# Four waits and places changed in an eight-core audio tower kernel, with identity products in five more pauses

### What does this kernel compute?

```python
h = _L0_tok_ref(x, L0_tok_w)                          # pooling
h = h + _L0_attn_ref(_layernorm(h), ...)              # 6 heads, softmax over 1024 keys
h = h + _L0_ffn_ref(_layernorm(h), ...)               # 8 routed + 1 shared gated experts (silu)
h = h + _L1_attn_ref(_layernorm(h), ...)              # (q k^T / sqrt(d)) * M, M = 0.99 ** (i - j) for i >= j
h = h + _L1_ffn_ref(_layernorm(h), ...)               # 3 routed + 1 shared gated experts (silu)
h = h + _L2_attn_ref(_layernorm(h), ...)              # 12 centres, then a dense 768-wide gelu layer and a norm
h = h + _L2_ffn_ref(_layernorm(h), ...)               # 8 experts, gelu, weights from a two-layer router, norm
h = h + _L3_attn_ref(_layernorm(h), ...)              # 12 heads in integer arithmetic, log2 softmax
h = h + _L3_ffn_ref(_layernorm(h), ...)               # 8 experts, gelu, 768 wide, top 2 of a softmax router
```

### Which lines change?

Four waits or places: GpSimd's low part after one by VectorE waits for that one ("port turn"); the decay table of the second attention gets a semaphore of its own, which only VectorE waits for, after the values; the split of the second expert's output weights moves from ahead of the integer attention's output to behind the next phase's norm; the first addition is deferred only in gated experts. Beside these, `keep_busy` adds identity products, whose results nobody reads, in five pauses: before the fourth natural product of the first attention (6), in each pair of the integer heads after the first (4), behind the experts of the phases `g2_` (24) and `f2_` (30), and behind the integer attention's output product (14).

```diff
--- before.py
+++ after.py
@@ -45,6 +45,12 @@
 TAIL = D - P
 
 WARMING = 6
+
+
+def keep_busy(pe, out, k, count):
+
+    for _ in range(count):
+        pe.matmul(out, k.ident[:, :], k.ident[:, :], start=True, stop=True)
 
 SAME = (1.0, 0.0, ALU.mult, ALU.add)
 
@@ -516,8 +522,7 @@
         if warm:
 
             pe.wait_ge(moments_ready, warm)
-            for _ in range(WARMING):
-                pe.matmul(k.psum[:, 3, 0:P], k.ident[:, :], k.ident[:, :], start=True, stop=True)
+            keep_busy(pe, k.psum[:, 3, 0:P], k, WARMING)
         for g in range(blocks):
             if not normalise:
                 for signal, value in ready[g:g + 1]:
@@ -729,13 +734,19 @@
                 self.split_expert(pool, e)
 
         def vector(dve):
-            for e in range(self.ahead):
+            self.split_out(dve, 0)
+
+        return Stage(gpsimd=gpsimd, vector=vector if self.out_by_vector else None)
+
+    def later_split(self):
+        def vector(dve):
+            for e in range(1, self.ahead):
                 self.split_out(dve, e)
 
-        return Stage(gpsimd=gpsimd, vector=vector if self.out_by_vector else None)
-
-
-def experts_stage(phase, k, name, target, weights, norm, bias_dram=None, out_bias_dram=None, tiles=TILES, meanwhile=None):
+        return Stage(vector=vector)
+
+
+def experts_stage(phase, k, name, target, weights, norm, bias_dram=None, out_bias_dram=None, tiles=TILES, meanwhile=None, busy_after=0):
 
 
 
@@ -852,6 +863,7 @@
                     last.then_inc(down, 1)
 
         pipelined(up, go_down)
+        keep_busy(pe, k.psum[:, 3, 0:P], k, busy_after)
 
     def scalar(act):
         def activate(e, e2, turn):
@@ -884,6 +896,7 @@
         own = Own(dve, own_sem)
         choosing = iter(())
         PER_CHUNK = 4
+        deferred = weighted and gated
         comb = flat(k.comb)
 
         def products(e, e2, b, turn):
@@ -907,7 +920,7 @@
                 if s == 1:
                     for _ in range(PER_CHUNK):
                         next(choosing, None)
-                if s == 2 and weighted and f == min(1, chunks - 1):
+                if s == 2 and deferred and f == min(1, chunks - 1):
                     add_step(0, 0, 0, 1)
             low(n, s, chunks - 1, n % HID_SLOTS)
 
@@ -917,7 +930,7 @@
                               ALU.subtract).then_inc(hidden, 1)
 
         def add(e, e2, b, turn):
-            if weighted and e == 0 and b == 0:
+            if deferred and e == 0 and b == 0:
                 return
             add_step(e, e2, b, turn)
 
@@ -1124,6 +1137,8 @@
             if t == 2:
                 wait(pe, s["v_low"], TILES // 2)
                 wait(pe, s["shift_copied"], TILES // 2)
+            if t == 3:
+                keep_busy(pe, psO[:, 0, 0:P], k, 6)
             for blk in range(2):
                 wait(pe, s["top_ready"], 2 * (t - 3) + blk + 1)
                 pe.matmul(first_banks[t % 3][:, blk, :], q3[0:Q3, 0, slice(t, SEQ, TPS)], k3[0:Q3, 0, blk * BLOCK:(blk + 1) * BLOCK],
@@ -1383,6 +1398,9 @@
         for u in range(STEPS):
             if u % TPS not in DVE_LOWS:
                 wait(eng, s["high_ready"], u + 1)
+                if (u - 1) % TPS in DVE_LOWS:
+
+                    wait(eng, s["low_by_dve"], u // TPS * len(DVE_LOWS))
                 wait(eng, s["weighed"], u - LOW_SLOTS + 1)
                 eng.tensor_tensor(expo_low[:, u % LOW_SLOTS, :], expo[:, u % SLOTS, :], expo_high[:, u % HIGH_SLOTS, :].bitcast(F32),
                                   ALU.subtract).then_inc(s["low_ready"], 1)
@@ -1408,7 +1426,7 @@
     qkT = sb("qkT", [KP, 2, KC, SEQ])
     scores = sb("scores", [P, 2, TPS, BLOCK])
     psQ, psS, psO = banks(k, 0, 2), banks(k, 2, 2), banks(k, 4, 2, 2)
-    names = "loaded v_ready v_copied qk_ready qk_copied scores_ready scores_copied out_ready out_added".split()
+    names = "loaded decay_in v_ready v_copied qk_ready qk_copied scores_ready scores_copied out_ready out_added".split()
     s = {n: sem(n) for n in names}
     blocks = SEQ // BLOCK
     keys = [(sb_ + 1) * TPB for sb_ in range(blocks)]
@@ -1424,12 +1442,12 @@
         sp.dma_start(w[:, :, :, :], w_dram).then_inc(s["loaded"], 16)
         sp.dma_start(qkb[:, :, :], qk_bias).then_inc(s["loaded"], 16)
         sp.dma_start(vb[:, :], v_bias.partition_broadcast(P)).then_inc(s["loaded"], 16)
-        sp.dma_start(decay[:, :], decay_dram).then_inc(s["loaded"], 16)
+        sp.dma_start(decay[:, :], decay_dram).then_inc(s["decay_in"], 16)
 
     def tensor(pe):
         for signal, value in norm.done:
             pe.wait_ge(signal, value)
-        pe.wait_ge(s["loaded"], 64)
+        pe.wait_ge(s["loaded"], 48)
         values_program(pe, psQ, w[:, :, 2, :], s["v_ready"], s["v_copied"], xnT=k.xnT)
         pe.wait_ge(s["v_copied"], TILES // 2)
         xnT = k.xnT
@@ -1466,7 +1484,7 @@
         weigh(blocks - 1)
 
     def scalar(act):
-        act.wait_ge(s["loaded"], 64)
+        act.wait_ge(s["loaded"], 48)
         for n in range(QPB):
             part, m, blk = n // (KC * blocks), n // blocks % KC, n % blocks
             act.wait_ge(s["qk_ready"], n + 1)
@@ -1474,11 +1492,12 @@
                            bias=qkb[:, part, m:m + 1]).then_inc(s["qk_copied"], 1)
 
     def vector(dve):
-        dve.wait_ge(s["loaded"], 64)
+        dve.wait_ge(s["loaded"], 48)
         for n in range(TILES // 2):
             dve.wait_ge(s["v_ready"], n + 1)
             dve.tensor_tensor(values[:, 2 * n:2 * n + 2, :], psQ[:, n % 2, 0:2 * D].rearrange("p (a b) -> p a b", b=D),
                               across(vb[:, :], 2), ALU.add).then_inc(s["v_copied"], 1)
+        dve.wait_ge(s["decay_in"], 16)
         h = flat(k.h)
         def add(q):
             if q == blocks - 1:
@@ -1961,6 +1980,8 @@
             if a + 2 < UNITS:
                 scores(a + 2)
                 scores(b + 2)
+            if 0 < p < PAIRS:
+                keep_busy(pe, psO[:, OWN_TILES * D:OWN_TILES * D + P], k, 4)
             if a < UNITS:
                 rest(a)
             if b >= 4:
@@ -2201,6 +2222,7 @@
             for j in range(KC):
                 last = pe.matmul(psY[:, t, :], oT[:, j, t * P:(t + 1) * P], q.w_out[:, j, :], start=(j == 0), stop=(j == KC - 1))
         last.then_inc(y_ready, 1)
+        keep_busy(pe, k.psum[:, 3, 0:P], k, 14)
 
     return Stage(scalar=scalar, vector=vector, tensor=tensor)
 
@@ -2262,7 +2284,7 @@
                 turn = norm_stage(phase, k, "g2_n_", k.acc, normalise=False, split=True, ready=attention.done)
                 norm2 = affine_norm_stage(phase, k, "n6_", k.acc, 1e-12, a["a2_gamma"], a["a2_beta"])
                 feed_forward = experts_stage(phase, k, "g2_", k.acc, g2_weights, turn, a["g2_in_bias"], a["g2_out_bias"],
-                                             meanwhile=norm2.ahead)
+                                             meanwhile=norm2.ahead, busy_after=24)
                 norm2.ready(feed_forward.done)
                 run(nc, [norm1, attention, g2_weights.first_loads(), constants, g2_weights.first_split(), norm2.early, turn, feed_forward, norm2])
             with Phase(nc, "") as phase:
@@ -2270,7 +2292,7 @@
                 norm1 = norm_stage(phase, k, "f2_n_", k.h, Router("softmax", 8, a["f2_router"], logit_bias=a["f2_bias"], eps=1e-8,
                                                                  hidden=(a["f2_hidden"], a["f2_hidden_bias"])), split=True, warm=1)
                 norm2 = affine_norm_stage(phase, k, "n8_", k.xn, LN_EPS, a["f2_gamma"], a["f2_beta"])
-                experts = experts_stage(phase, k, "f2_", k.xn, f2_weights, norm1, a["f2_in_bias"], meanwhile=norm2.ahead)
+                experts = experts_stage(phase, k, "f2_", k.xn, f2_weights, norm1, a["f2_in_bias"], meanwhile=norm2.ahead, busy_after=30)
                 norm2.ready(experts.done)
                 run(nc, [f2_weights.first_loads(), norm1, f2_weights.first_split(), norm2.early, experts, norm2])
             with Phase(nc, "") as split_phase:
@@ -2292,7 +2314,7 @@
                         sp.dma_start(out.rearrange("(t p) d -> p t d", p=P), k.own[:, :, :]).then_inc(stored, 16)
                         sp.wait_ge(stored, 16)
 
-                    run(nc, [norm, experts, Stage(sync=store)])
+                    run(nc, [norm, f3_weights.later_split(), experts, Stage(sync=store)])
 
 
 # ---- launch: eight cores; the weights are only transposed, split into chunks and put side by side ----
```

### What does the profiler show before the change?

The page is one execution under the profiler, slowest core; times in us unless marked ns, Lnnn a source line. Parts: engine busy times, 40 slices in busy tenths (PEclk is TensorE's granted clock), DMA queues, the critical chain, the costliest instruction groups (busy, mean ns, idle before and its releaser), DMA issues. The chain is left out here.

```text
span 1060.9 us, 13175 instructions; the slowest of 8 cores (1050.3 to 1060.9 us)
## 1 busy us (share of the span) xinstructions
PE 871.9 (82%) x4336; PEld 694.3 (65%) x4336; DVE 715.5 (67%) x1699; ACT 484.9 (46%) x715; POOL 387.3 (37%) x514
## 2 busy tenths in 40 slices
PE   4888888788999997898999798957993777654786
PEld 4756666467888886557788658846882533334785
DVE  6586664457667676235666663687998689985895
ACT  2337777442333332203333321533553389983772
POOL 3028777583554430404240050163523122253230
PEclk9758999889999999899899999988997855765998
DMA  5301112021112000501000400031102000002240
GB/s 121 77 13 31 35 25 83 1 83 32 52 48 65 12 1 7 165 1 42 0 2 0 123 1 1 1 82 27 43 2 104 1 1 1 1 1 67 99 159 28
DMA packets 23796, 43.40 MB, mean 41 GB/s; under 512 B 10704, under 2 KB 15184, under 8 KB 23728
## 3 DMA queue, kind: packets, MB, share of 16 engines
q1 hardware_dynamic: 23728, 42.55, 14.2%
HBM read 37.60 MB, written 0.20 MB: 36 GB/s over the span
## 5 line engine op out<-in xcount | busy, mean ns | idle before, releaser
L847 PE MATMUL psum<-f_wb_split,f_hid_high 128*128 128x384 f32 x440 | 136.6, 375 | 18.4 <-DVE xn L954 9.9
L875 ACT ACTIVATE f_hid_high<-f_hid 128x512 fp32r<-128x512 f32 (+1 forms) x158 | 89.6, 567 | 71.4 <-DVE f_hid L901 67.7
L901 DVE TENSOR_TENSOR f_hid<-f_silu,psum 128x512 f32<-128x512 f32 x78 | 53.6, 687 | 92.9 <-ACT f_silu L867 92.8
L916 DVE TENSOR_TENSOR f_hid_low<-f_hid,f_hid_high 128x512 fp32r<-128x512 f32 (+1 forms) x158 | 102.5, 656 | 18.2 <-ACT f_hid_high L875 15.2
L849 PE MATMUL psum<-f_wb_split,f_hid_low 128*128 128x192 f32 x440 | 113.3, 257 | 0.0
L1387 POOL TENSOR_TENSOR a_expo_low<-po_expo,a_expo_high 128x1024 fp32r<-128x1024 f32 x42 | 100.0, 2413 | 17.6 <-PE psum L1165 9.5
L847 PEld LDWEIGHTS psum<-f_wb_split,f_hid_high 128*128 128x128 f32 x440 | 86.3, 196 | 24.8 <-issue 22.3
L867 ACT ACTIVATE f_silu<-psum 128x512 f32<-128x512 f32 x78 | 46.7, 599 | 110.1 <-PE psum L322 110.1
L849 PEld LDWEIGHTS psum<-f_wb_split,f_hid_low 128*128 128x128 f32 x440 | 87.7, 199 | 1.2
L322 PE MATMUL psum<-x_high,f_wa_high 128*128 128x512 f32 x188 | 76.3, 406 | 4.7 <-POOL f_wa_low L662 3.1
L954 DVE SCALAR_TENSOR_TENSOR h<-psum,f_weight,h 128x192 f32<-128x192 f32 x208 | 75.1, 412 | 6.5 <-PE psum L849 3.9
(11 more groups left out here) (382 smaller groups left out, 2199.9 us busy)
## 6 DMA issues: line engine op xcount, KB each, us to landing
f_w_wa<-in_f_in SPq DMA_DIRECT2D x21, 768.0 KB, 5.6
f_w_wb<-in_f_out SPq DMA_DIRECT2D x8, 576.0 KB, 6.4
f_w_wb<-in_f_out SPq DMA_DIRECT2D x13, 288.0 KB, 3.1
f_w_wa<-in_f_in SPq DMA_DIRECT2D x8, 256.0 KB, 2.6
po_expo<-in_x SPq DMA_DIRECT2D x2, 768.0 KB, 7.4
a_q<-po_qk_high SPq DMA_DIRECT2D x12, 128.0 KB, 2.4
a_k<-po_qk_high SPq DMA_DIRECT2D x12, 128.0 KB, 2.4
f_w_wb<-in_f_out SPq DMA_DIRECT2D x8, 192.0 KB, 2.6
```

Of the source, the lines that this page charges most:

```text
L847: pe.matmul(psD[:, s % OUT_SLOTS * tpb + t, 0:2 * D], hid_high[:, s % 2, f, cols], wb_split[:, e2, f].rearrange("p a b -> p (a b)"), start ...
L875: act.activation(hid_high[:, s % 2, f, :], hid[:, n % HID_SLOTS, :], ACT.Copy).then_inc(high_ready, 1)
L901: dve.tensor_tensor(hid[:, n % HID_SLOTS, :], silu[:, n % 2, :], psA[:, 2 * (n % 2) + 1, 0:block], ALU.mult).then_inc(chunk_ready, 1)
L916: dve.tensor_tensor(hid_low[:, s % 2, f, :], hid[:, slot, :], hid_high[:, s % 2, f, :].bitcast(F32), ALU.subtract).then_inc(hidden, 1)
```

### How long did it take before?

| what | value |
|---|---|
| time, median of 2 runs | 1063.94 us (1062.49 to 1065.39) |
| the profiled execution: time, span | 1062.88 us, 1060.9 us (core 7; others from 1050.3) |
| busy: PE, PEld, DVE, ACT, POOL | 82%, 65%, 67%, 46%, 37% |
| mean granted TensorE clock, core 7 | 0.882 |
| granted clock in the integer heads, 840 to 960 us | 0.64 |
| granted clock from 961 to 985 us (output, next norm, first experts) | 0.60 |
| six identity products (12 records) at the granted clock 0.5 | 2.93 us |
| pause before a pair's first rest product in the heads (line 1925, at 878.84 us) | 0.54 us |
| pauses at the ends of the two second-layer experts (PE, ended by the next norm's variance) | 10.12 us and 13.19 us |
| the same ahead of the last norm | 7.71 us |
| VectorE idle behind the last norm (976.8 to 980.6 us) | 3.83 us |
| GpSimd's low part of an exponential (line 1387), VectorE's (line 1312) | 2390 ns median x42; 1702 ns median, 1215 to 4109, x6 |

### What was expected?

It took chains of short waits between engines, not one engine's work, as the bound; 4.5 + 1.5 + 3 + 2 = 11 us off 1063.9 gave 1053 us, 8 in 10 between 1044 and 1063.

### What happened to the run time?

The edit saved 0.94% of the run time.

The changed kernel took 1054.47 us in the median of its executions, the kernel before 1065.67 us beside it: a ratio of 0.9906, with a 95% interval from 0.9879 to 0.9933. It is faster by about 1%, 10 to 11 us. In some executions the cores of one die or of both are granted a lower clock and take longer; the ratio leaves these out.

What follows compares the result with a forecast made beforehand.

Steps and rivals of the forecast that it cites:

- the four terms: Sum over the kernel: 4.5 us second attention, 1.5 integer attention's output, 3 integer heads, 2 for the rest.
- the sum's term for this part: First attention, six products and GpSimd's wait: 0.5 us gained; VectorE's low parts get faster, GpSimd starts later.
- The decay semaphore: Second attention's projection: not waiting for the decay table frees 3.3 us, faster products 1.2 more; 4.5 us together.
- The heads: Integer heads: four products per pause lift the clock for half of the eleven pairs, gaining 3 us.
- opposite case: Integer heads: clock stays at 1.2 GHz, products take 1.7 us, rest products come 1.2 later; 13 us lost, 1069 total.
- The late split: Integer attention's output: 2.1 us of VectorE work leave, mostly lost at the barrier; last experts' clock returns 1.5; together 1.5.
- The first addition at its own place: The two Gelu experts with routers: the place of the first add gains 1 us.
- The products that fill other pauses: Other identity products, mostly in pauses ended by VectorE: 0.5 us gained.

### Why was the prediction right in the sum, and where its terms were wrong?

The forecast was 1053 us from 1063.9, 11 us less; measured were 1054.5 from 1065.7. The direction, the size and the range held. Three of the four terms it was made of did not, and part of the agreement is luck: in the mean of the cores the gain is 7.4 us, and only the slowest core, which sets the time, gained 10 to 11.

**The main cause is the changed waits, not the identity products.** Undisturbed cores are those that kept their usual mean clock; what follows are their mean spans over all executions of a run. With the four waits and places alone they took 1049.3 and 1048.4 us in two runs; with all of the change 1048.5; before 1055.9. With the identity products alone they took 1055.6. So the waits make 7 of the 7.4 us that a core gains in the mean, and the products net nothing that can be seen (0.3 us, with a standard error of about 1), though the mean granted clock rose from 0.88 to above 0.905. Of the four waits only the port turn (GpSimd waits for VectorE's low part) was also run alone; the worth of the other three is read from the stretches of the traces.

**The largest single part is the port turn, which the forecast gave 0.5 us together with the six products beside it.** GpSimd makes seven of eight low parts in the first attention, VectorE the eighth. When VectorE's started while GpSimd was making one, it ended 1.08 to 1.11 us after GpSimd's (all 40 cases: the first five of six on each of the eight cores). Undisturbed it takes 1.22 us; the first of the six waited out two of GpSimd's pieces and took 3.9 to 5.3 us, and TensorE waited 2.86 us for it on core 1. The next ones took 1.70 us. In one case on each core GpSimd's piece was the one that waited, 3.4 us in place of 2.4. With GpSimd waiting for VectorE's part, all six take 1.22 us and the stretch shrinks from 147.1 to 144.2 us: 5.5 us are gained by the fourth of the six and 2.5 lost again in the last two periods, where TensorE waits for GpSimd. With that wait as the only change, undisturbed cores took 1052.0 us against 1055.8; with that wait alone taken out of the changed kernel, 1051.8 against 1048.5. The failed step is the sum's term for this part: the forecast saw that VectorE's parts get faster and GpSimd starts later, but it does not say how it came to 0.5, and it does not name TensorE's wait for the longest of them (the median was 1.70 us, the longest 4.1 on the core it read). The Trainium skill, in the page "SBUF — State Buffer", section "Who interferes with whom", states that a VectorE instruction with two SBUF inputs contends with a GpSimd instruction that reads SBUF. Both kinds are met here, and the trace agrees on that: 3.9 to 5.3 and 1.70 us beside GpSimd's piece, 1.22 without.

**The decay semaphore was priced rightly for the slowest core only.** The projection of the second attention waited for the decay table, which it doesn't read. The forecast of 4.5 us came from core 7: 3.3 us of its pause of 4.18, and 1.2 us in the projection's products, which should run less of their time at the lower clock. There the pause fell by 3.0 us (to 1.15) and the products by 1.7 (7.12 to 5.47), and the stretch by 4.6, so this mechanism was right. In the mean it was 1.9 us (51.5 to 49.6), because on other cores the table landed earlier: the pause was 2.83 us on core 1. But the metric is the slowest core: in the profile before, the second attention took 49.9 to 54.0 us, after it 49.2 to 49.5 on seven cores and 51.0 on one. That is part of why the slowest core gained 10 us and the mean one 7.4. In the two profiled executions the slowest core of the kernel before, core 7, became 10.7 us shorter: 4.6 us of it in the second attention and 4.1 in the first. What the semaphore alone is worth to the slowest core was not measured.

**The heads gained nothing in their pairs, where 3 us were forecast; the forecast's mechanism (a higher clock shortens a pair) and that of its opposite case (at the lower clock the products delay the pair's own) both took place and cancelled.** Four products take 1.16 us at the higher clock, and TensorE still waits 0.71 us for VectorE behind them; a pair takes 8.67 us, before 8.75. At 1.2 GHz they take 2.08 us (the opposite case said 1.7, but from 2.93 us for six follow 1.95 for four), fill the whole pause, and a pair takes 10.0 us, before 9.5. The rest products come 1.26 us later, as that case said (1.2), but the pair grows by 0.5 us only, so eleven such pairs would cost 5.5 us and not 13. The forecast's own sum was short too: 0.75 us in half of eleven pairs makes 4.1 us, not 3. The mean granted clock in the pairs rose from 0.65 or 0.67 to 0.82, but each pair at the lower level paid 0.5 us. Eleven pairs took 113.1 us against 113.3 in the mean; seven of the eight cores took 112.9 to 113.9 (before 112.8 to 113.6). The eighth, on which none of the last eight pairs took more than 8.76 us, took 109.3, so a gain like the forecast one is there where the clock stays up. Only the units behind the last pair, which have no products, gained: 1.3 us, and without the heads' products they took 18.2 us again.

**The late split took its time off as forecast, but the clock returned nothing.** With the four waits and no products VectorE's stretch there fell from 8.0 to 5.9 us, the 2.1 us that were forecast. In the changed kernel it fell to 6.3: the heads' products let VectorE come there earlier, and one split runs beside GpSimd's work (1.76 us in place of 1.36). The 14 products then held the phase barrier for 2.2 us in place of 1.2, as forecast; with the waits alone it stayed at 1.16. They held TensorE for 5.1 us (forecast 6). The 1.5 us that the higher clock was to return in the last experts did not come: that layer took 85.1 us with the products and 85.2 without (medians; before 84.5). Its first 12 us were granted 0.86 in place of 0.60, but without any products it was 0.80 on most cores too, and behind them the clock was lower than before (0.94 in place of 1.00 in the next 28 us). All the products from the heads on add up to nothing: 1.3 us gained in the last units, 0.4 lost in VectorE's work behind them (6.3 against 5.9 us), 1.0 at the barrier. It is open whether the 14 products would return something by themselves: with only the heads' products left out, on cores whose mean clock was lower, the last layer took 82.9 us (median) in place of 85.1.

**Smaller terms.** The first addition at its own place: forecast 1 us, the third expert layer fell by 0.7 in the mean and the last one, which has it too, did not; no run changed it alone. The products that fill other pauses: forecast 0.5 us. From the norm that ends the dense layer to the next one it is 13.8 us in both kernels, behind the third expert layer 12.7 in both, so the 24 and 30 products there gained nothing. The second expert layer and the centre attention became longer by 0.4 and 0.8 us in the mean; why is left open.

So the sum held because errors offset each other. By the mean core the forecast gave 2.4 us too little to the first attention (0.5 forecast, 2.9 measured), 2.6 too much to the second (4.5 and 1.9), 1.5 too much to the heads (3 forecast, 1.5 measured with the last units) and 1.0 too much to the output, its barrier and the last experts (1.5 and 0.5). With the smaller terms that leaves about 7.5 us, near the 7.4 that the mean core gained; that the slowest core gained over 3 us more brought the result back to 11.

### What carries over to other kernels?

When two engines share a stream of elementwise work, look at the longest instance on each and at what waits for it, not at the median: here one piece of 3.9 to 5.3 us among pieces of 1.70 held TensorE up, and a wait that lets VectorE go first took 3 us off the stage. Such a wait also costs: in the two periods in which the others needed the engine that waits, 2.5 of the 5.5 us were lost again. Products that only keep TensorE's clock up gained nothing here that can be seen: what a pair won at the higher clock (8.67 us in place of 9.5) was lost where the clock fell all the same (10.0 us) and ahead of a barrier (1.0 us). A semaphore shared by several transfers held every reader here until the last one had landed, and in a kernel of several cores the core whose transfer is latest can set the time.

### What did the runs show of the hardware that was not expected?

- A VectorE piece of 1.22 us that started beside a GpSimd piece of the same kind (2.39 us) ended 1.08 to 1.11 us after it, in all 40 cases. Where GpSimd made two back to back, VectorE waited out both on all eight cores: 3.9 to 5.3 us, 2.7 to 4.1 more than undisturbed and more than one GpSimd piece. Later in the same stage VectorE got in between two pieces, and GpSimd's second took 3.4 us. Why it was once the one and once the other is open.
- The clock fell while TensorE was busy without a pause: in the kernel before, core 7 was granted 1.00 from 44 to 48 us, 0.54 from 48 to 52 and 0.50 from 52 to 60, with TensorE busy in all 16 us. From 52 to 60 us the cores were granted 0.50 to 0.71 before and 0.59 to 0.85 in the changed kernel, which has six products there; the stage was no shorter for them: with the products alone its stretch took no less than 146.1 us.
- In the changed kernel the heads' pairs follow a pattern of three on most cores: 8.67, 8.67 and 10.0 us. Before it was mostly 9.5 and 8.75. Why it is one in three was not tried.
